# Linear attention and tree FFN on 8 cores: the feature map of the next tile's queries computed one tile earlier on VectorE

## The chip, the cores and the metric

The kernel runs on all 8 cores of one Trainium2 chip, each core with its own two of the 16 sequences and without any exchange between cores. The metric is the device time in microseconds of the slowest core. Engines are named as in the profile: PE is TensorE, PEld its weight loads, DVE is VectorE, ACT is ScalarE, SP is the queue that issues the x loads and the stores, POOL is GpSimd, which only issues the weight loads.

## The reference, cut to what matters

```python
xn = layernorm(x)                                  # x: (16, 2048, 1024)
# attention, 16 heads of 64
q = feature_map(xn @ Wq.T + bq); k = feature_map(xn @ Wk.T + bk); v = xn @ Wv.T + bv
# feature_map(z) = z + 1 where z > 0, exp(z) elsewhere
kv = einsum('bhnd,bhnm->bhdm', k, v)               # over one sequence
norm = max(einsum('bhnd,bhd->bhn', q, k.sum(n)), 1e-6)
attn = (einsum('bhnd,bhdm->bhnm', q, kv) / norm) @ Wo.T + bo
# FFN: 8 binary trees of 255 nodes, WIDTH = 2040
logits = xn @ W_in.T + b_in
# from the root down, the sign of a node's logit picks the child
masked = silu(logits) * (node lies on its tree's path)
out = x + attn + masked @ W_out.T
```

## The kernel before

A core has 32 tiles of 128 tokens (two sequences of 16 tiles), each 1024 wide. There are two stages, and all semaphores and the order on every engine are written out by hand: `em.wait(engine, events)` puts waits on an engine's queue, `em.sig` makes an instruction signal. An engine does what the program emits for it in the order in which it is emitted.

**Stage 1** (the loop at line 338, up to about 390 us) computes the layer norm's statistics, K and V of all tiles, and sums K^T V and K per sequence in PSUM, then evacuates them to `s_kvb` and `s_ksb`. The change leaves it alone.

**Stage 2** (the loop at line 636, `for t in range(NT)`) goes over the same 32 tiles again. PSUM holds two accumulators `p_acc` (tile t uses `p_acc[t % 2]`), one logits buffer `p_L` for half of the FFN's width, and `p_tr` for transposes. One round of the loop, for tile t and in part already for t+1:

- TensorE computes Q of tile t+1 (`emit_qmm`, L460 and L462) and phase 0 of its logits, the first half of the width (`emit_logits`, L479, with the bias in L484).
- VectorE computes the feature map of tile t's Q, in two halves of 512 columns (`emit_phiq_half`): L535 combines `p_acc` and the exponential in `s_scr2` into `s_phiq`, L540 multiplies by `s_ksb`, L544 sums per head, L552 and L556 make the reciprocal, L560 writes the normalized `s_qp`. Six instructions a half.
- VectorE multiplies the path mask and the activations (`emit_mask_final`, L601 and L605) into `s_masked`.
- TensorE transposes `s_qp` (L655 for half 0, L660 for half 1), ScalarE copies it out (L665, L668), TensorE multiplies by `s_kvb` into `p_acc` (L675, L684), and ScalarE copies the result to `s_ap` (L691, L694).
- TensorE transposes `s_masked` (L699, L701), and ScalarE copies it to `s_mT` (L705, L707, L708).
- TensorE multiplies by Wo (L715, L717). Meanwhile VectorE adds the Q bias of tile t+1 in place (`emit_qbias`, L469), ScalarE computes the tanh of the phase 0 logits (`emit_ffn_tanh`, L492) and then `exp(-relu(-q))` in two instructions (`emit_echain`, L519 and L522).
- VectorE makes the decisions of tile t+1 from the tanh (L502, L506), then the activation (L513), which reads `p_L` for the last time and so frees it for phase 1, then the path mask level by level (`emit_mask_levels`, L574 and six times L586).
- TensorE transposes the normed x of tile t+2 (L267, copied out in L273) and multiplies by W_out (L744, 32 matmuls of 512 columns, two halves of 16).
- VectorE adds x to each half (L752, L756). SP stores the tile (L762) and, behind it, loads x of tile t+3 (L193); VectorE norms it (L201).
- TensorE computes phase 1 of the logits of tile t+1 (L479 again), ScalarE its tanh, VectorE its activation (L513). This L513 frees `p_L` for phase 0 of tile t+2.

Before the loop, `emit_...` calls do the same for tile 0. The waits that matter here are these: `emit_logits` waits for the tanh and the activation of the phase before (`war_Lp`); the transposes wait for `s_qp` half by half and for `s_masked`; the first phiq half waits for the exp:

```python
        if h5 == 0:
            em.wait("V", ev_e2_t, ev_qmm_t, war_scr.get("phiq"))
```

and the x load goes through SP behind the store, which waits for L756:

```python
        em.wait("Y", ev_fin)
        i = Y.dma_start(out=y_d[tok0:tok0 + 128, :], in_=s_out[buf])
        ev_prev_out[buf] = em.sig(i, f"so{buf}", 16)

        if t + 3 < NT:
            ev_x2 = emit_xload(NT + t + 3)
            ln_for_xnt = emit_ln(NT + t + 3, ev_x2)
```

Of the kernel before, what the change touches and what calls it, by code (L numbers as in the profile page):

```python
# [72 lines left out]
def build_nc():  # L73
# [189 lines left out]
    def emit_xnt(t, ev_xn, war_bank, p_dst):  # L263
        buf = t % 2
        em.wait("T", ev_xn, ev_ident, war_bank)
        for c in range(8):
            i = T.transpose(p_dst[:, 128 * c:128 * (c + 1)],  # L267
                            s_xn[buf][:, 128 * c:128 * (c + 1)], s_ident)
        ev_tr = em.sig(i, "st")
        war_xn[buf] = ev_tr  # L270
        war_ln[buf] = ev_tr
        em.wait("S", ev_tr, war_xnt[buf])
        i = S.copy(s_xnt[buf], p_dst[:, 0:1024])  # L273
        ev = em.sig(i, "ss")
        return ev, ev_tr
# [62 lines left out]
    for t in range(NT):  # L338
# [50 lines left out]
        ev_e2 = em.sig(i, "ss")  # L389
# [28 lines left out]
        if t + 4 < NT:  # L418
# [17 lines left out]
             for i in range(2)]  # L436
# [9 lines left out]
    war_scr = {"scr2": em.war.get(("scr2",)),  # L446
               "phiq": em.war.get(("sq",))}
# [81 lines left out]
    def emit_phiq_half(t, h5, ev_e2_t, ev_qmm_t):
        acc = p_acc[t % 2]  # L530
        bb = t // TPB
        hc = 512 * h5
        if h5 == 0:
            em.wait("V", ev_e2_t, ev_qmm_t, war_scr.get("phiq"))
        i = V.scalar_tensor_tensor(s_phiq[:, hc:hc + 512], acc[:, hc:hc + 512],  # L535
                                   0.0, s_scr2[:, hc:hc + 512],
                                   ALU.max, ALU.add)
        ev_phiq = em.sig(i, "sv")
        em.wait("V", ev_phiq, ksb_evac[bb], em.war.get(("scr1",)))
        i = V.tensor_tensor(s_scr1[:, hc:hc + 512], s_phiq[:, hc:hc + 512],  # L540
                            s_ksb[bb][:, hc:hc + 512], ALU.mult)
        ev_np = em.sig(i, "sv")
        em.wait("V", ev_np)
        i = V.reduce_sum(  # L544
            s_norm[:, 8 * h5:8 * h5 + 8].rearrange("p (h o) -> p h o", o=1),
            s_scr1[:, hc:hc + 512].rearrange("p (h d) -> p h d", h=8),
            axis=AX.X)
        ev_seg = em.sig(i, "sv")
        if h5 == 1:
            em.war[("scr1",)] = ev_seg  # L550
        em.wait("V", ev_seg)
        i = V.tensor_scalar(s_norm[:, 16 + 8 * h5:24 + 8 * h5],  # L552
                            s_norm[:, 8 * h5:8 * h5 + 8], EPS_AT, None, ALU.max)
        e = em.sig(i, "sv")
        em.wait("V", e)
        i = V.reciprocal(s_norm[:, 16 + 8 * h5:24 + 8 * h5],  # L556
                         s_norm[:, 16 + 8 * h5:24 + 8 * h5])
        ev_rn = em.sig(i, "sv")
        em.wait("V", ev_rn, war_scr.get("qp"))
        i = V.tensor_tensor(  # L560
            s_qp[:, hc:hc + 512].rearrange("p (h d) -> p h d", h=8),
            s_phiq[:, hc:hc + 512].rearrange("p (h d) -> p h d", h=8),
            rn_ap_h(h5), ALU.mult)
        ev_qp = em.sig(i, "sv")
        return ev_phiq, ev_qp

    def emit_mask_levels(t, dec_nd):
        pb = t % 2
        dnb = s_dn[pb]
        pstep = s_masked.ap[0][0]  # L570
        dnstep = dnb.ap[0][0]
        em.wait("V", *dec_nd)
        em.wait("V", war_scr.get("masked"))
        i = V.tensor_scalar(  # L574
            bass.AP(tensor=s_masked.tensor, offset=s_masked.offset + 8,
                    ap=[[pstep, 128], [8, 2], [1, 8]]),
            bass.AP(tensor=dnb.tensor, offset=dnb.offset,
                    ap=[[dnstep, 128], [1020, 2], [1, 8]]),
            0.5, None, ALU.mult)
        ev_m = em.sig(i, "sv")  # L580
        for d in range(1, DEPTH):
            sdd = PAR * 2**d
            o = PAR * (2**d - 1)
            o2 = PAR * (2**(d + 1) - 1)
            em.wait("V", ev_m)
            i = V.tensor_tensor(  # L586
                bass.AP(tensor=s_masked.tensor, offset=s_masked.offset + o2,
                        ap=[[pstep, 128], [sdd, 2], [1, sdd]]),
                bass.AP(tensor=s_masked.tensor, offset=s_masked.offset + o,
                        ap=[[pstep, 128], [0, 2], [1, sdd]]),  # L590
                bass.AP(tensor=dnb.tensor, offset=dnb.offset + o,
                        ap=[[dnstep, 128], [1020, 2], [1, sdd]]),
                ALU.mult)
            ev_m = em.sig(i, "sv")
        return ev_m

    def emit_mask_final(t, ev_lev, silu_evs):
# [28 lines left out]
    av2 = emit_ffn_acts(0, th2, 1)  # L626
    war_Lp = [th2, av2[0]]
    mlev0 = emit_mask_levels(0, av1[1:])
    xnTe_next, _ = emit_xnt(NT + 1, ln1, ev_xnTe0, p_tr)
    ev_x3 = emit_xload(NT + 2)  # L630
    ln_for_xnt = emit_ln(NT + 2, ev_x3)
    cur = dict(ev_e2=ev_e2_0, ev_qb=ev_qb0, mlev=mlev0,
               silu=[av1[0], av2[0]])
    war_trhi = None

    for t in range(NT):
# [5 lines left out]
        nxt = {}  # L642
# [1 line left out]
            nxt["ev_qmm"] = emit_qmm(t + 1, xnTe_next)  # L644
            nxt["_L1"] = emit_logits(t + 1, 0)

        ev_phiq0, ev_qp0 = emit_phiq_half(t, 0, cur["ev_e2"], cur["ev_qb"])
        ev_phiq1, ev_qp1 = emit_phiq_half(t, 1, None, None)
        ev_mk = emit_mask_final(t, cur["mlev"], cur["silu"])
        war_scr["scr2"] = ev_phiq1  # L650
        war_scr["phiq"] = ev_qp1

        em.wait("T", ev_qp0, xnTe_next)
        for c in range(4):
# [67 lines left out]
        if t + 1 < NT:  # L722
            nxt["ev_qb"] = emit_qbias(t + 1, nxt["ev_qmm"])
            nxt["_th1"] = emit_ffn_tanh(t + 1, nxt["_L1"], 0)
            nxt["ev_e2"] = emit_echain(t + 1, nxt["ev_qb"])

        if t + 1 < NT:
            av = emit_ffn_acts(t + 1, nxt["_th1"], 0)
# [40 lines left out]
        if t + 1 < NT:  # L769
            ev_L2n = emit_logits(t + 1, 1)  # L770
            th2 = emit_ffn_tanh(t + 1, ev_L2n, 1)
            av2 = emit_ffn_acts(t + 1, th2, 1)
# [3 lines left out]
        cur = nxt  # L776
# [46 lines left out]
```

How the kernel before makes its waits and increments, by code:

```python
    def wait(self, e, *evs):  # L57
        for ev in evs:
            if ev is None:
                continue
            s, v = ev
            if v <= self.seen[e][s]:
                continue
            self.eng[e].wait_ge(self.sems[s], v)
            self.seen[e][s] = v
# [1 line left out]
    def sig(self, inst, s, k=1):  # L67
        self.cnt[s] += k
        inst.then_inc(self.sems[s], k)
        return (s, self.cnt[s])
```

## Time and profile before

| | us |
|---|---|
| median of the timed runs (2) | 1381.67 (1380.64 to 1382.7) |
| the profiled execution, device time | 1382.13 |
| its span, first to last instruction of the slowest core | 1381.1 |
| spans of all cores | 1370.7 to 1381.1 |
| TensorE busy on that core | 1185.1 (86%) |
| VectorE busy | 709.2 (51%) |
| ScalarE busy | 472.5 (34%) |

Around the span lies about 1 us. A busy share is a mean over both stages and says nothing of who waits for whom; a wait or an idle time counts only where it lies on the chain that sets the end. The mean granted clock of TensorE is 0.897 of full speed on this core: 1.00 stands for 2.4 GHz, 0.50 for 1.2 GHz.

### The profile page before, as it was taken

Reading aid. Unit: us, or ns where it says so; the run is one execution under the profiler, and the core shown is the slowest. Engines: PE = TensorE matmul, PEld = TensorE weight load, DVE = VectorE, ACT = ScalarE, POOL = GpSimd, SP = SyncE. Lnnn points to the kernel's source line nnn. Section 1 sums busy time; section 2 is a strip of 40 time slices with the busy share of each in tenths; the row PEclk is TensorE's granted clock in tenths of the full one; section 3 lists DMA queues with packets and bytes.
Section 4 is the critical chain, followed back from the end, with each engine's and each line's share of the span. In section 5 each row is a group of like instructions: output and inputs, shape, how many; then the busy total and the mean of one; then the engine's idle time right before and its main releaser. Section 6 shows DMA issues by size and latency. Waiting matters only on the chain.

```text
span 1381.1 us, 17594 instructions; the slowest of 8 cores (1370.7 to 1381.1 us)
## 1 busy us (share of the span) xinstructions
PE 1185.1 (86%) x6602; PEld 558.0 (40%) x6602; DVE 709.2 (51%) x1230; ACT 472.5 (34%) x592; POOL 8.5 (1%) x15
## 2 busy tenths in 40 slices
PE   3788988889778999898889989988999889988996
PEld 0334434434324444444344444444444444434443
DVE  3455556555545554455554544555545444555453
ACT  1454555455313332222233322222333222223331
POOL 1000000000000000000000000000000000000000
PEclk9989899899878999999988999998889999998898
DMA  9990110211160000111000001100000011000000
GB/s 182 189 179 31 62 62 31 62 48 45 32 105 31 31 31 31 51 42 32 31 31 31 31 31 50 43 31 31 31 32 31 31 46 47 31 32 31 31 16 31
DMA packets 21602, 68.28 MB, mean 49 GB/s; under 512 B 2071, under 2 KB 2071, under 8 KB 21520
## 3 DMA queue, kind: packets, MB, share of 16 engines
q1 hardware_dynamic: 14112, 50.40, 11.1%
q0 software_dynamic: 7408, 16.76, 7.8%
q8 instruction: 54, 0.88, 0.3%
q14 instruction: 28, 0.23, 0.1%
HBM read 67.13 MB, written 16.78 MB: 61 GB/s over the span
## 4 chain that ended last, share of the span: by engine, by line
PE 52%; DVE 24%; DMA 12%; issue 6%; ACT 4%; DVEq 1%; SPq 1%; POOL 0%; ACTq 0%; POOLq 0%
PE p_acc L744 16%; DMA s_x<-x 9%; PE p_acc L715 5%; PE p_acc L717 5%; PE p_tr L699 4%; PE p_kq L370 4%; DVE s_scr L540 3%; DVE s_qp L560 3%; DVE s_norm L544 3%; PE p_kq L376 3%; DVE s_phiq L535 3%; DVE s_acts L513 3%; PE p_kq L346 3%; DMA s_wkv<-wvt 3%; PE p_v L370 2%
## 5 line engine op out<-in xcount | busy, mean ns | idle before, releaser
L479 PE MATMUL p_L<-s_win,s_xnt 128*128 128x510 bf16 x1024 | 234.1, 381 | 13.9 <-DVE s_acts L513 13.1
L744 PE MATMUL p_acc<-s_wkv,s_mT 128*128 128x512 bf16 (+1 forms) x1024 | 226.5, 379 | 0.0
L492 ACT ACTIVATE s_acts<-p_L 128x1020 bf16<-128x1020 f32 x64 | 66.3, 1036 | 314.3 <-PE p_L L484 314.3
L479 PEld LDWEIGHTS p_L<-s_win,s_xnt 128*128 128x128 bf16 x1024 | 98.0, 98 | 144.6 <-issue 31.2
L744 PEld LDWEIGHTS p_acc<-s_wkv,s_mT 128*128 128x128 bf16 (+1 forms) x1024 | 98.9, 98 | 114.0
L715 PE MATMUL p_acc<-s_wo,s_ap 128*128 128x512 bf16 x256 | 119.6, 467 | 0.0
L717 PE MATMUL p_acc<-s_wo,s_ap 128*128 128x512 bf16 x256 | 115.8, 453 | 0.0
L460 PE MATMUL p_acc<-s_wq,s_xnt 128*128 128x512 bf16 x256 | 98.7, 386 | 3.0 <-ACT s_xnt L273 3.0
L201 DVE TENSOR_SCALAR s_xn<-s_x,s_stats 128x1024 bf16<-128x1024 f32 x32 | 25.9, 812 | 146.0 <-DMA s_x<-x 146.0
L665 ACT COPY s_qpt<-p_tr 128x512 bf16<-128x512 bf16 x32 | 18.7, 585 | 234.8 <-PE p_tr L655 234.8
L462 PE MATMUL p_acc<-s_wq,s_xnt 128*128 128x512 bf16 x256 | 98.3, 384 | 0.0
L660 PE MATMUL p_tr<-s_ident,s_qp 128*128 128x128 bf16 x128 | 17.1, 280 | 86.1 <-DVE s_qp L560 86.1
L502 DVE TENSOR_SCALAR s_dn<-s_acts 128x1020 bf16<-128x1020 bf16 x32 | 13.7, 427 | 143.1 <-ACT s_acts L492 143.1
L513 DVE SCALAR_TENSOR_TENSOR s_acts<-s_acts,p_L 128x1020 bf16<-128x1020 bf16 x64 | 77.4, 1209 | 16.8 <-ACT s_acts L492 16.8
L346 PE MATMUL p_kq<-s_wkv,s_xnt 128*128 128x512 bf16 x344 | 82.2, 388 | 1.4 <-ACT s_xnt L273 1.4
L586 DVE TENSOR_TENSOR s_masked<-s_masked,s_dn 128x32 bf16<-128x32 bf16 (+2 forms) x192 | 64.1, 334 | 20.8 <-DVE s_masked L586 1.1
L273 ACT COPY s_xnt<-p_xnt 128x1024 bf16<-128x1024 bf16 x32 | 32.4, 1012 | 108.4 <-PE p_xnt L267 108.4
L756 DVE TENSOR_TENSOR s_out<-p_acc,s_x 128x512 f32<-128x512 f32 x32 | 22.1, 692 | 86.0 <-PE p_acc L744 86.0
L267 PE MATMUL p_xnt<-s_ident,s_xn 128*128 128x128 bf16 x256 | 24.0, 249 | 45.9 <-DVE s_xn L255 45.9
L699 PE MATMUL p_tr<-s_ident,s_masked 128*128 128x128 bf16 x480 | 55.7, 307 | 0.0
L370 PE MATMUL p_kq<-s_wkv,s_xnt 128*128 128x512 bf16 x168 | 52.4, 468 | 0.0
L346 PEld LDWEIGHTS p_kq<-s_wkv,s_xnt 128*128 128x128 bf16 x344 | 34.2, 100 | 44.0 <-issue 5.9
(119 smaller groups left out, 1567.1 us busy)
## 6 DMA issues: line engine op xcount, KB each, us to landing
s_x<-x SPq DMA_DIRECT2D x64, 512.0 KB, 4.3
y<-s_out SPq DMA_DIRECT2D x32, 512.0 KB, 2.9
s_win<-wint POOLq DMA_DIRECT2D x1, 4080.0 KB, 91.9
s_wkv<-woutt POOLq DMA_DIRECT2D x1, 3840.0 KB, 28.8
s_wkv<-wkt POOLq DMA_DIRECT2D x1, 2048.0 KB, 21.6
s_wkv<-wvt POOLq DMA_DIRECT2D x1, 2048.0 KB, 36.2
s_wq<-wqt POOLq DMA_DIRECT2D x1, 2048.0 KB, 48.2
s_wo<-wot POOLq DMA_DIRECT2D x1, 2048.0 KB, 64.1
```

The costliest lines, as they stand in the source:

```text
L346: i = T.matmul(bk, s_xnt[buf][:, 128 * c:128 * (c + 1)], s_wkv[:, 1024 * c + 512 * half:1024 * c + 512 * (half + 1)], start=(c == 0), stop ...
L370: i = T.matmul(BNK[r2], s_xnt[buf][:, 128 * c:128 * (c + 1)], s_wkv[:, 8192 + 1024 * c:8192 + 1024 * c + 512], start=(c == 0), stop=(c == 7))
L460: T.matmul(acc[:, 0:512], lhs, s_wq[:, 1024 * c:1024 * c + 512], start=(c == 0), stop=(c == 7))
L462: i = T.matmul(acc[:, 512:1024], lhs, s_wq[:, 1024 * c + 512:1024 * (c + 1)], start=(c == 0), stop=(c == 7))
L479: T.matmul(p_L[:, 512 * k4:512 * k4 + 510], lhs, s_win[:, WIDTH * c + 510 * kk:WIDTH * c + 510 * (kk + 1)], start=(c == 0), stop=False)
L492: i = S.activation(s_acts[pb][:, 1020 * phase:1020 * (phase + 1)].rearrange("p (b c) -> p b c", b=2), srcL, AF.Tanh, scale=0.5)
L513: i = V.scalar_tensor_tensor(sl, sl, 1.0, srcL, ALU.add, ALU.mult)
L586: i = V.tensor_tensor(bass.AP(tensor=s_masked.tensor, offset=s_masked.offset + o2, ap=[[pstep, 128], [sdd, 2], [1, sdd]]), bass.AP(tensor= ...
L699: i = T.transpose(p_tr[:, 128 * jc:128 * (jc + 1)], s_masked[:, 128 * jc:128 * (jc + 1)], s_ident)
L715: T.matmul(acc[:, 0:512], lhs, s_wo[:, 1024 * c:1024 * c + 512], start=(c == 0), stop=False)
L717: i = T.matmul(acc[:, 512:1024], lhs, s_wo[:, 1024 * c + 512:1024 * (c + 1)], start=(c == 0), stop=False)
L744: i = T.matmul(acc[:, 512 * half:512 * (half + 1)], lhs, s_wkv[0:kj, 1024 * j + 512 * half: 1024 * j + 512 * (half + 1)], start=False, sto ...
```

## The change

The two phiq halves move into a helper, `emit_phiq_pair`, which is called for tile t+1 in round t, right behind `emit_echain(t + 1, ...)`, instead of for tile t at the head of round t. For tile 0 it is called before the loop. The buffers stay as they are: `s_phiq`, `s_qp`, `s_scr2` and `s_norm` are still single, and the events that guard them are recorded in the helper. Nothing is computed differently.

```diff
+    def emit_phiq_pair(t, ev_e2, ev_qb):
+        ev_phiq0, ev_qp0 = emit_phiq_half(t, 0, ev_e2, ev_qb)
+        ev_phiq1, ev_qp1 = emit_phiq_half(t, 1, None, None)
+        war_scr["scr2"] = ev_phiq1
+        war_scr["phiq"] = ev_qp1
+        return {"phiq0": ev_phiq0, "qp0": ev_qp0,
+                "phiq1": ev_phiq1, "qp1": ev_qp1}
...
     mlev0 = emit_mask_levels(0, av1[1:])
+    phi0 = emit_phiq_pair(0, ev_e2_0, ev_qb0)
     xnTe_next, _ = emit_xnt(NT + 1, ln1, ev_xnTe0, p_tr)
...
-    cur = dict(ev_e2=ev_e2_0, ev_qb=ev_qb0, mlev=mlev0,
-               silu=[av1[0], av2[0]])
+    cur = dict(mlev=mlev0, silu=[av1[0], av2[0]], **phi0)
...
-        ev_phiq0, ev_qp0 = emit_phiq_half(t, 0, cur["ev_e2"], cur["ev_qb"])
-        ev_phiq1, ev_qp1 = emit_phiq_half(t, 1, None, None)
+        ev_phiq0 = cur["phiq0"]; ev_qp0 = cur["qp0"]
+        ev_phiq1 = cur["phiq1"]; ev_qp1 = cur["qp1"]
         ev_mk = emit_mask_final(t, cur["mlev"], cur["silu"])
-        war_scr["scr2"] = ev_phiq1
-        war_scr["phiq"] = ev_qp1
...
             nxt["ev_e2"] = emit_echain(t + 1, nxt["ev_qb"])
+            nxt.update(emit_phiq_pair(t + 1, nxt["ev_e2"], nxt["ev_qb"]))
```

On VectorE, in the middle of a round before, the Q bias of tile t+1 (L469, into `p_acc1`) is followed directly by the decisions and the activation of its phase 0 (L502 to L513, in `s_dn1` and `s_acts1`):

```order
618 L601 TENSOR_TENSOR s_masked<-s_acts0,s_masked 128x2032
619 L605 TENSOR_SCALAR s_masked<-s_acts0 128x8
620 L469 TENSOR_TENSOR p_acc1<-p_acc1,s_bq_b 128x1024
621 L502 TENSOR_SCALAR s_dn1<-s_acts1 128x1020
622 L506 TENSOR_SCALAR s_dn1<-s_acts1 128x1020
623 L513 SCALAR_TENSOR_TENSOR s_acts1<-s_acts1,p_L 128x1020
```

The same place now (the helper shifts line numbers from L567 on, so L601 is L609; of the twelve phiq instructions the first three and the last stand here):

```order
621 L469 TENSOR_TENSOR p_acc1<-p_acc1,s_bq_b 128x1024 [waits st]
622 L535 SCALAR_TENSOR_TENSOR s_phiq<-p_acc1,s_scr2 128x512 [waits ss,sv]
623 L540 TENSOR_TENSOR s_scr1<-s_phiq,s_ksb0 128x512 [waits sv]
624 L544 TENSOR_REDUCE s_norm<-s_scr1 128x8 [waits sv]
...
633 L560 TENSOR_TENSOR s_qp<-s_phiq,s_norm 128x512 [waits sv]
634 L502 TENSOR_SCALAR s_dn1<-s_acts1 128x1020
635 L506 TENSOR_SCALAR s_dn1<-s_acts1 128x1020
636 L513 SCALAR_TENSOR_TENSOR s_acts1<-s_acts1,p_L 128x1020
```

L535 now stands between L469 and L502 and waits there for ScalarE (`ss`), and L502 to L513 stand behind the last phiq instruction.

At the end of a round and the start of the next before, VectorE has the residual adds (L752, L756), the layer norm (L201), the activation of phase 1 (L513) and the feature map of the tile that comes next:

```order
602 L752 TENSOR_TENSOR s_out1<-p_acc1,s_x1 128x512
603 L756 TENSOR_TENSOR s_out1<-p_acc1,s_x1 128x512
604 L201 TENSOR_SCALAR s_xn0<-s_x0,s_stats 128x1024
605 L513 SCALAR_TENSOR_TENSOR s_acts0<-s_acts0,p_L 128x1020
606 L535 SCALAR_TENSOR_TENSOR s_phiq<-p_acc0,s_scr2 128x512
```

The same place now (L752 and L756 are L759 and L763):

```order
614 L759 TENSOR_TENSOR s_out1<-p_acc1,s_x1 128x512
615 L763 TENSOR_TENSOR s_out1<-p_acc1,s_x1 128x512
616 L201 TENSOR_SCALAR s_xn0<-s_x0,s_stats 128x1024
617 L513 SCALAR_TENSOR_TENSOR s_acts0<-s_acts0,p_L 128x1020
618 L609 TENSOR_TENSOR s_masked<-s_acts0,s_masked 128x2032
```

The phiq instructions are gone from between L513 and the final mask.

## Rows read from the trace of the kernel before

**Rows 1.** The page: span, and busy time of each engine with its share
```profile
span 1381.1 us, 17594 instructions; the slowest of 8 cores (1370.7 to 1381.1 us)
...
PE 1185.1 (86%) x6602; PEld 558.0 (40%) x6602; DVE 709.2 (51%) x1230; ACT 472.5 (34%) x592; POOL 8.5 (1%) x15
```

**Rows 2.** Waits: engine, line <- what it waited for: total us, times, longest
```profile
DVE s_xn L201 <- DMA s_x<-x: 146.0, 29, 6.3
...
DVE s_dn L502 <- ACT s_acts L492: 143.1, 32, 4.6
...
PE p_tr L660 <- DVE s_qp L560: 86.1, 32, 3.1
...
PE p_L L479 <- DVE s_acts L513: 13.1, 21, 3.3
```

**Rows 3.** Line L756: duration min/median/max in ns, first and last start
```profile
L756 DVE TENSOR_TENSOR s_out<-p_acc,s_x x32: 691/692/692, 429.6 to 1377.6; 128x512 f32<-128x512 f32 x32
```

**Rows 4.** Timeline of one tile, TensorE: start us, us, engine, line, operation
```profile
705.54 3.62 PE L479 MATMUL p_L<-s_win,s_xnt 128*128 128x510 bf16 x16
...
713.44 3.62 PE L479 MATMUL p_L<-s_win,s_xnt 128*128 128x510 bf16 x16 [0.19 <-DVE s_acts L513]
...
717.52 0.40 PE L655 MATMUL p_tr<-s_ident,s_qp 128*128 128x128 bf16 x4
...
722.55 1.78 PE L699 MATMUL p_tr<-s_ident,s_masked 128*128 128x128 bf16 x15
...
728.97 0.61 PE L267 MATMUL p_tr<-s_ident,s_xn 128*128 128x128 bf16 x8
```

**Rows 5.** The same timeline, VectorE (DVE) and ScalarE (ACT)
```profile
705.81 0.69 DVE L756 TENSOR_TENSOR s_out<-p_acc,s_x 128x512 f32<-128x512 f32 x1 [2.70 <-PE p_acc L744]
...
711.36 0.81 DVE L201 TENSOR_SCALAR s_xn<-s_x,s_stats 128x1024 bf16<-128x1024 f32 x1 [4.86 <-DMA s_x<-x]
...
712.09 1.21 DVE L513 SCALAR_TENSOR_TENSOR s_acts<-s_acts,p_L 128x1020 bf16<-128x1020 bf16 x1
...
713.21 0.69 DVE L535 SCALAR_TENSOR_TENSOR s_phiq<-p_acc,s_scr 128x512 f32<-128x512 f32 x1
...
718.01 0.58 ACT L665 COPY s_qpt<-p_tr 128x512 bf16<-128x512 bf16 x1 [7.20 <-PE p_tr L655]
...
720.35 1.21 DVE L601 TENSOR_TENSOR s_masked<-s_acts,s_masked 128x2032 bf16<-128x2032 bf16 x1
...
721.25 0.59 ACT L668 COPY s_qpt<-p_tr 128x512 bf16<-128x512 bf16 x1 [2.66 <-PE p_tr L660]
...
724.53 1.01 ACT L705 COPY s_mT<-p_tr 128x1024 bf16<-128x1024 bf16 x1 [1.24 <-PE p_tr L701]
...
726.40 1.05 ACT L492 ACTIVATE s_acts<-p_L 128x1020 bf16<-128x1020 f32 x1
...
727.62 0.43 DVE L502 TENSOR_SCALAR s_dn<-s_acts 128x1020 bf16<-128x1020 bf16 x1 [4.61 <-ACT s_acts L492]
...
728.30 1.21 DVE L513 SCALAR_TENSOR_TENSOR s_acts<-s_acts,p_L 128x1020 bf16<-128x1020 bf16 x1
...
728.46 1.06 ACT L522 ACTIVATE s_scr<-s_scr 128x1024 f32<-128x1024 f32 x1
...
729.70 2.52 DVE L586 TENSOR_TENSOR s_masked<-s_masked,s_dn 128x32 bf16<-128x32 bf16 x6
```

**Rows 6.** Chain that ended last: start us, us, what
```profile
729.58 6.93 PE p_acc L744 x32
```

**Rows 7.** Three stretches: busy us (instructions) by engine, PEclk, DMA share, GB/s
```profile
713.40:720.00 6.60, 4.48 (x22) 1.82 (x22) 5.56 (x12) 0.58 (x1) 0.00 (x0) 1.00 0.00 0
720.00:726.80 6.80, 5.96 (x43) 3.76 (x44) 2.90 (x4) 4.01 (x7) 0.00 (x0) 0.50 0.01 2
726.80:743.00 16.20, 16.20 (x81) 7.33 (x80) 6.22 (x14) 4.65 (x5) 0.00 (x0) 1.00 0.20 65
```

**Rows 8.** Timeline, the last tile's tanh of phase 0
```profile
1339.63 1.05 ACT L492 ACTIVATE s_acts<-p_L 128x1020 bf16<-128x1020 f32 x1
```

## The prediction

> **What bounds the kernel now.** The page comes first. The slowest core's span is 1381.1 us, TensorE is busy for 86% of it and VectorE for 51% [rows 1]. That reads like a TensorE-bound kernel, so the next view is the waits. Four recur once a tile in the second stage [rows 2]: VectorE's L201 waits 146.0 us for the x load (29 times, 5.0 us each), L502 waits 143.1 us for ScalarE's tanh (32 times), TensorE's L660 waits 86.1 us for `s_qp` (32 times, 2.7 us each), and TensorE's L479 waits only 13.1 us for L513. L756 runs from 429.6 to 1377.6 us, 32 times [rows 3], so one tile takes (1377.6 - 429.6)/31 = 30.58 us. What I am after is which waits form the loop that closes once a tile.
>
> The timeline of one tile shows that loop, TensorE's part in [rows 4], the others' in [rows 5]. L756 starts at 705.81. Then L201 waits 4.86 us for the x load that SP issued behind the output store, L513 follows at 712.09, the two phiq halves run from 713.21 to 720.35, and L660 can start only behind them, some 2.7 us after L655 (717.52, 0.40 us) was done. From there TensorE runs the attention, the mask transposes (L699, 722.55), Wo and the 32 matmuls of L744 (6.93 us, from 729.58 [rows 6]), and L756 comes again. So the phiq halves, 720.35 - 713.21 = 7.14 us, lie on the loop, partly beside L479 (713.44 to 717.5) and partly in a TensorE hole of some 2.7 us. The granted clock pays for that hole: it is 1.00 (2.4 GHz) from 713.4 to 720.0, 0.50 (1.2 GHz) from 720.0 to 726.8, behind the hole, and 1.00 after it [rows 7]. The 6.8 us at half speed hold L699 and the first Wo matmuls.
>
> **What the change moves.** No instruction is added or removed. On VectorE the twelve phiq instructions of tile t+1 go from behind L513 of phase 1 to directly behind L469. There they wait for L522 (the exp), and L502, L506, L513 of phase 0, the seven mask instructions, both residual adds, the store, the next x load (issued by SP behind the store), L201 and L513 of phase 1 all queue behind them. On TensorE, ScalarE and SP no order changes.
>
> What it removes: L655, L660 and the attention no longer wait for `s_qp`; that is the 2.7 us hole, and with it the reason for the half clock there. L601 follows L513 directly, so `s_masked` is ready before TensorE asks for it.
>
> What it adds I get by walking the new loop, with T0 as the start of L492 of phase 0, 726.40 in the trace. L492 stands behind L708 on ScalarE, which the change leaves alone.
> - L492 to the end of L522: 728.46 + 1.06 - 726.40 = 3.12 us [rows 5]; 0.17 us for the signal (L492 ended at 727.45, L502 began at 727.62). The pair starts at T0 + 3.3.
> - The pair, 7.14 us: T0 + 10.4.
> - L502, L506, L513: from 727.62 to 728.30 + 1.21, 1.89 us: T0 + 12.3. This L513 frees `p_L`. TensorE was ready for it at 705.54 in its own tile, 0.27 us before L756, which is T0 + 9.9 with L744's end at about 736.3 [rows 4, 6]. A hole of at least 2.6 us opens in front of L479 of phase 1.
> - L574 and L586: L586 ends at 729.70 + 2.52 = 732.22, 2.71 us after L513: T0 + 15.0.
> - The two residual adds now run back to back, 2 x 0.69 us [rows 3]: T0 + 16.4. Before, L756 ended at about T0 + 10.9.
> - The x load's wait, 4.86 us: L201 at T0 + 21.3; L201 to L513 is 0.73 us, L513 1.21, 0.14 to TensorE: L479 of phase 0 starts at T0 + 23.4. TensorE was ready at 12.5 + 4.1 (phase 1 and bias) + 3.5 (the 16 matmuls of L460 and L462 at the pace of L744, 6.93/32 us each) = T0 + 20.1. Second hole, 3.3 us.
> - L479 to L655: 717.52 - 713.44 = 4.08 us [rows 4]: T0 + 27.4.
> - L655 to L665 0.49 us, the two copies back to back 1.17 us, from L668's end to L699 722.55 - 721.84 = 0.71 us: L699 at T0 + 29.8.
> - L699 to L705 is 1.98 us at 1.2 GHz. At 2.4 GHz the eight transposes of L267 take 0.61 us against 1.78 us for fifteen of L699 at half clock, so I take 1.2 us for this step: 1.2 to 2.0.
> - L705 to L492: 726.40 - 724.53 = 1.87 us. The loop closes at T0 + 32.9 (full clock) to T0 + 33.7.
>
> So the new loop is 2.3 to 3.1 us longer than 30.58. The store and load transfers are no slower than before; they are asked for later.
>
> One cost has no row of before: what the clock does behind the two new holes. The nearest rows are the hole of 2.7 us, behind which 6.8 us ran at half clock [rows 7]. From below: the half clock falls on L479 of phase 1 and L460/L462, which have 3.3 us of slack, and costs nothing. From above: it falls on all of L479 of phase 0, which is on the loop; 6.8 us at half speed do 3.4 us of work, so it costs 3.4 us. The two holes compete: when the first slows TensorE down, the second shrinks. I take about 0.6 us a tile, nearer the lower end, since the holes are of the same size as the one of before and only the second's slow stretch costs anything. That makes 33.5 us a tile, 2.9 more.
>
> The Trainium skill speaks here too (TensorE: Matmul & The Clock Gate, section "HAM oscillation — how this bites in real kernels"): a wait that recurs every tile makes the clock fall every tile, and the throttled time costs half of itself. The trace agrees for the hole of before, 0.50 in 720.0 to 726.8. By that rule alone the second hole would cost the upper end, which is rival B.
>
> The first and last tiles differ. Loads stop three tiles before the end, so the walked loop holds for 29 of the 31 steps. In the last tile nothing stands between L513 of phase 1 and L601. Its L492 starts at 1339.63 [rows 8] and L756 at 1377.6, 38.0 us. Now: 12.5 + 4.1 + about 3.7 (tanh, L513, L601) = 20.3 to L699, then 729.58 - 722.55 = 7.0 less up to 1.5 for the clock to L744, then 7.0: 33 to 34.3 us. I take 4 us off, 7 at most. The step before it comes out even: a load no longer delays it, but its phase 0 is late by 2.6 us. Phase 1 of the kernel (keys and values) and the weight loads are untouched.
>
> Sum: 29 x 2.9 = 84, less 4, is 80 us. The profiled execution took 1382.13 us, so 1462; against the median of 1381.67 that is the same within half a microsecond. A measurement can tell about 2% (28 us) from no change.
>
> **Rivals.**
> - A, the forecast: 32.9 to 34.6 us a tile. From 29 x 2.3 - 7 = 60 to 29 x 4.0 - 4 = 112 us more, 1442 to 1494. The upper end gives half of the clock's 3.4 us to the loop. For it: each step is a row, and VectorE's slack is gone because the pair stands behind a wait. 0.83.
> - B, the half clock covers L479 of phase 0 in every tile: 32.9 + 3.4 = 36.3, 29 x 5.7 - 4 = 161, 1543 us. For it: a hole of the right length directly in front. Against it: the slow stretch of the first hole fills the second. 0.07.
> - C, faster: the pair hides in VectorE's 49% idle time, so the hole and the half clock are simply gone. This decides at T0 + 9.9: if L513 of phase 0 is done by then, L479 of phase 1 starts on time. I count 12.3, so 2.4 us would have to be missing. Then the loop is 4.86 + 0.73 + 1.35 + 4.08 + 2.37 (to L699) + 4.9 (L699 to L744 at full clock) + 6.93 + 0.8 = 26.0 us, and 31 x 4.6 = 142 us less, 1240. It would need VectorE to pass the waiting pair and take L502 first. Against it: behind L201's wait of 4.86 us no VectorE instruction starts [rows 5]. 0.04.
> - D, no change: the steps behind the pair overlap by 2 to 3 us more than I count, the lost hole pays for the new one, and the time stays within 28 us of 1382. It needs the tile to grow by less than 1 us. 0.06.
>
> The Trainium skill has a rule that decides against C (same page, section "Architectural detail: the array is 16× 32×32, not 1× 128×128"): the vector engine takes its queue strictly in order. The trace agrees, by L201's 4.86 us.
>
> **How the numbers follow.** The predicted time is A's, 1462 us. The range 1438 to 1502 holds A with a few us on each side and leaves out B, C and D, together a little under 0.2. Slower by over 2% is A and B with a bit of doubt, 0.91; within 2% 0.06; faster by over 2% 0.03.
>
> **What would show it.** Right: L660's wait for `s_qp` gone; L479's wait for L513 up from 13 us to about 31 x 2.6 + 29 x 3.3, some 175 us; L535 waiting 2 to 6 us for L522; the wait in front of L752 and L756 gone, since VectorE comes late and not TensorE; L201 still at about 4.9 us; L756 some 33.5 us apart; granted clock 1.00 at L699. Wrong: if L513 of phase 0 ends within 10 us of L492, if the x load's wait shrinks, or if L756 stays under 31.5 us apart, then the walk is wrong at that step. If it is over 35 apart, the clock was taken too low.

## The result and the profile after

The changed kernel takes 1448.99 us (median of 11 runs) against 1382.08 us (median of 10 runs beside it). The ratio is 1.0479, with a 95% interval of 1.0458 to 1.0500: 4.8% slower, some 66 us. Where a median and a ratio below do not fit together, as in e3, the ratio counts, since it leaves disturbed runs out. The prediction was 1462 us, range 1438 to 1502, slower with a chance of 0.91.

The page of the changed kernel, to be read beside [rows 1]:

```profile
span 1446.2 us, 17625 instructions; the slowest of 8 cores (1437.0 to 1446.2 us)
...
PE 1190.7 (82%) x6602; PEld 533.6 (37%) x6602; DVE 707.2 (49%) x1230; ACT 466.4 (32%) x592; POOL 8.5 (1%) x15
```

Hardly any engine has more work than before: VectorE is busy for 707.2 us against 709.2, ScalarE for 466.4 against 472.5, and TensorE's 1190.7 us are 5.6 more than 1185.1, for the same 6602 matmuls. The loss is nearly all waiting. The waits of the changed kernel (total us, times, longest) stand against [rows 2]:

```profile
DVE s_phiq L535 <- ACT s_scr L522: 308.6, 31, 11.5
...
DVE s_xn L201 <- DMA s_x<-x: 145.6, 29, 6.2
PE p_L L479 <- DVE s_masked L582: 114.8, 31, 4.1
...
PE p_L L479 <- DVE s_acts L513: 40.2, 28, 4.3
```

L660's wait for `s_qp` (86.1 us before) is gone from the list. In its place TensorE waits in front of L479 twice a tile: 114.8/31 = 3.7 us for phase 1 (the first hole) and 40.2/28 = 1.4 us for phase 0 (the second hole), 155 us in all where it had been 13. The profile puts the first of these down to L582, but L582 is the instruction behind L513, and both signal on VectorE's one counter; in the timeline below L513 ends at 765.81 and L479 starts at 765.96. The wait is for L513. L535's new wait of 10 us a tile is mostly VectorE with nothing to do: it arrives early now and stands there until the exp is done.

The timeline of one tile, to be read beside [rows 4, 5]; its T0 is 753.43:

```profile
748.35 0.40 PE L661 MATMUL p_tr<-s_ident,s_qp 128*128 128x128 bf16 x4
...
750.40 1.01 PE L705 MATMUL p_tr<-s_ident,s_masked 128*128 128x128 bf16 x15
...
753.43 1.06 ACT L492 ACTIVATE s_acts<-p_L 128x1020 bf16<-128x1020 f32 x1
...
756.72 0.69 DVE L535 SCALAR_TENSOR_TENSOR s_phiq<-p_acc,s_scr 128x512 f32<-128x512 f32 x1 [9.84 <-ACT s_scr L522]
...
763.93 0.42 DVE L502 TENSOR_SCALAR s_dn<-s_acts 128x1020 bf16<-128x1020 bf16 x1
...
764.60 1.21 DVE L513 SCALAR_TENSOR_TENSOR s_acts<-s_acts,p_L 128x1020 bf16<-128x1020 bf16 x1
...
765.96 3.62 PE L479 MATMUL p_L<-s_win,s_xnt 128*128 128x510 bf16 x16 [3.68 <-DVE s_masked L582]
...
769.04 0.68 DVE L763 TENSOR_TENSOR s_out<-p_acc,s_x 128x512 f32<-128x512 f32 x1
...
774.60 0.81 DVE L201 TENSOR_SCALAR s_xn<-s_x,s_stats 128x1024 bf16<-128x1024 f32 x1 [4.88 <-DMA s_x<-x]
...
776.68 5.30 PE L479 MATMUL p_L<-s_win,s_xnt 128*128 128x510 bf16 x16 [3.02 <-DVE s_acts L513]
```

This is the walked loop, step by step:

| step | predicted | measured |
|---|---|---|
| the pair starts (L535) | T0 + 3.3 | T0 + 3.29 |
| it ends (L502 starts) | 10.4 | 10.50 |
| L513 of phase 0 ends | 12.3 | 12.38 |
| the residual adds end (L763) | 16.4 | 16.29 |
| L201 starts | 21.3 | 21.17 |
| L479 of phase 0 starts | 23.4 | 23.25 |
| L661 (L655 before) to the next T0 | 5.4 to 6.2 | 5.08 |

Each tile is one instruction of L763 (duration in ns, first and last start), as in [rows 3]:

```profile
L763 DVE TENSOR_TENSOR s_out<-p_acc,s_x x32: 681/682/691, 441.4 to 1442.7; 128x512 f32<-128x512 f32 x32
```

(1442.7 - 441.4)/31 = 32.30 us a tile against 30.58. Core by core and tile by tile the steps are uneven: 32.2 to 32.5 us in most tiles, called ordinary below, and 33 to 36 in some, the long ones. The clock shows in both kinds. Three stretches of a tile of the ordinary kind, columns as in [rows 7]:

```profile
722.60:733.30 10.70, 7.16 (x37) 3.12 (x34) 7.99 (x16) 2.23 (x3) 0.00 (x0) 1.00 0.01 2
733.30:738.50 5.20, 5.07 (x16) 1.87 (x16) 3.27 (x9) 0.00 (x0) 0.00 (x0) 0.68 0.09 35
738.50:766.00 27.50, 21.59 (x134) 10.23 (x134) 12.56 (x21) 8.97 (x12) 0.00 (x0) 1.00 0.10 32
```

The stretch of L705 and Wo is at 2.4 GHz now (1.00). The half clock has moved behind the new hole, 733.3 to 738.5, where L479 of phase 1 runs with slack behind it. The longer kind is the tile above that ends with L479 at 776.68: there the half clock lies on L479 of phase 0, which takes 5.30 us for its matmuls instead of 3.62, and this tile lasts 34.1 us. The next one has a late x load on top of it and lasts 35.2:

```profile
809.95 0.81 DVE L201 TENSOR_SCALAR s_xn<-s_x,s_stats 128x1024 bf16<-128x1024 f32 x1 [6.14 <-DMA s_x<-x]
...
812.03 5.14 PE L479 MATMUL p_L<-s_win,s_xnt 128*128 128x510 bf16 x16 [4.27 <-DVE s_acts L513]
```

How common the two are can be counted over the 29 full steps of all 8 cores, 232 in all. L479 of phase 0 was slow (over 4.5 us) in 30 of them, mostly by 1.3 to 1.7 us, which is 0.23 us on the mean of all steps. L201 waited over 5.5 us for its load in 24. In 197 steps the half clock lay on L479 of phase 1 alone, and there the median step, without late loads, is 32.4 us.

### The profile page after: what moved, and what is told of

Its sections match the earlier page's. It is cut to its first block, busy times and chain, and to the rows that moved or that the text cites. A ratio compares the mean times of both kernels' runs of the same rounds, so it can differ in the third digit from the quotient of the medians.

```text
span 1446.2 us, 17625 instructions; the slowest of 8 cores (1437.0 to 1446.2 us)
## 1 busy us (share of the span) xinstructions
PE 1190.7 (82%) x6602; PEld 533.6 (37%) x6602; DVE 707.2 (49%) x1230; ACT 466.4 (32%) x592; POOL 8.5 (1%) x15
## 3 DMA queue, kind: packets, MB, share of 16 engines
q1 hardware_dynamic: 14112, 50.40, 10.4%
## 4 chain that ended last, share of the span: by engine, by line
PE 34%; DVE 28%; issue 12%; ACT 12%; DMA 11%; DVEq 1%; SPq 1%; POOL 0%; ACTq 0%; POOLq 0%
PE p_L L479 10%; DMA s_x<-x 8%; PE p_kq L370 3%; DVE s_scr L540 3%; DVE s_norm L544 3%; DVE s_qp L560 3%; PE p_kq L376 3%; DVE s_phiq L535 3%; DVE s_masked L594 3%; DVE s_acts L513 3%; PE p_kq L346 3%; DMA s_wkv<-wvt 3%; ACT s_scr L522 2%; PE p_tr L705 2%; ACT s_acts L492 2%
## 5 line engine op out<-in xcount | busy, mean ns | idle before, releaser
L479 PE MATMUL p_L<-s_win,s_xnt 128*128 128x510 bf16 x1024 | 296.5, 454 | 155.1 <-DVE s_masked L582 114.8
L479 PEld LDWEIGHTS p_L<-s_win,s_xnt 128*128 128x128 bf16 x1024 | 111.7, 113 | 339.5 <-issue 270.1
L535 DVE SCALAR_TENSOR_TENSOR s_phiq<-p_acc,s_scr 128x512 f32<-128x512 f32 x64 | 44.0, 688 | 308.6 <-ACT s_scr L522 308.6
L721 PE MATMUL p_acc<-s_wo,s_ap 128*128 128x512 bf16 x256 | 98.4, 384 | 0.0
L723 PE MATMUL p_acc<-s_wo,s_ap 128*128 128x512 bf16 x256 | 98.3, 384 | 0.0
L201 DVE TENSOR_SCALAR s_xn<-s_x,s_stats 128x1024 bf16<-128x1024 f32 x32 | 25.9, 812 | 145.6 <-DMA s_x<-x 145.6
L346 PE MATMUL p_kq<-s_wkv,s_xnt 128*128 128x512 bf16 x344 | 88.6, 411 | 1.4 <-ACT s_xnt L273 1.4
L513 DVE SCALAR_TENSOR_TENSOR s_acts<-s_acts,p_L 128x1020 bf16<-128x1020 bf16 x64 | 77.5, 1211 | 12.7 <-ACT s_acts L492 12.7
L273 ACT COPY s_xnt<-p_xnt 128x1024 bf16<-128x1024 bf16 x32 | 32.4, 1013 | 108.8 <-PE p_xnt L267 108.8
L346 PEld LDWEIGHTS p_kq<-s_wkv,s_xnt 128*128 128x128 bf16 x344 | 35.7, 104 | 48.8 <-issue 26.9
L370 PE MATMUL p_kq<-s_wkv,s_xnt 128*128 128x512 bf16 x168 | 52.8, 471 | 0.0
L560 DVE TENSOR_TENSOR s_qp<-s_phiq,s_norm 128x512 bf16<-128x512 f32 x64 | 44.3, 693 | 8.8 <-DVE s_norm L556 5.4
L540 DVE TENSOR_TENSOR s_scr<-s_phiq,s_ksb 128x512 f32<-128x512 f32 x64 | 44.3, 692 | 7.0 <-DVE s_phiq L535 0.5
L544 DVE TENSOR_REDUCE s_norm<-s_scr 128x8 f32<-128x512 f32 x64 | 43.9, 686 | 6.9 <-DVE s_scr L540 0.5
```

Of the source, the lines that this page charges most:

```text
L346: i = T.matmul(bk, s_xnt[buf][:, 128 * c:128 * (c + 1)], s_wkv[:, 1024 * c + 512 * half:1024 * c + 512 * (half + 1)], start=(c == 0), stop ...
L370: i = T.matmul(BNK[r2], s_xnt[buf][:, 128 * c:128 * (c + 1)], s_wkv[:, 8192 + 1024 * c:8192 + 1024 * c + 512], start=(c == 0), stop=(c == 7))
L479: T.matmul(p_L[:, 512 * k4:512 * k4 + 510], lhs, s_win[:, WIDTH * c + 510 * kk:WIDTH * c + 510 * (kk + 1)], start=(c == 0), stop=False)
L513: i = V.scalar_tensor_tensor(sl, sl, 1.0, srcL, ALU.add, ALU.mult)
L721: T.matmul(acc[:, 0:512], lhs, s_wo[:, 1024 * c:1024 * c + 512], start=(c == 0), stop=False)
L723: i = T.matmul(acc[:, 512:1024], lhs, s_wo[:, 1024 * c + 512:1024 * (c + 1)], start=(c == 0), stop=False)
```

## The experiments

Two questions were open: does the loss sit in VectorE's queue order, through L513 of phase 0, the residual adds and the x load, or in the TensorE holes and their clock; and how much of it is the clock. Each row gives the ratio to the kernel before, which was run again beside each group of experiments, with its interval, and the mean distance of the second residual add on the slowest core, first to last start over 31.

| run | edit | ratio | us a tile |
|---|---|---|---|
| before | | 1 | 30.58 |
| after | | 1.0479 (1.0458 to 1.0500) | 32.30 |
| e1 | pair behind the mask levels | 1.0156 (1.0114 to 1.0197) | 31.2 |
| e2 | after, early x load | 1.0039 (1.0025 to 1.0052) | 30.6 |
| e3 | before, early x load | 0.9472 (0.9453 to 0.9492) | 28.2 |
| e4 | after, one more instruction in the pair | 1.0587 (1.0569 to 1.0606) | 33.0 |
| e5 | pair split | 0.9130 (0.9109 to 0.9152) | 26.8 |
| e6 | pair split, early x load | 0.8818 (0.8802 to 0.8833) | 25.3 |
| e7 | e2, hole filled | 0.9681 (0.9663 to 0.9699) | 29.0 |
| e8 | after, once more | 1.0441 (1.0419 to 1.0464) | 32.4 |
| e9 | after, both holes filled | 1.0433 (1.0363 to 1.0504) | 32.4 |
| e10 | after, exp ahead of tanh | 1.0267 (1.0210 to 1.0324) | 31.6 |

### e1: the pair behind the mask levels

```diff
-            nxt.update(emit_phiq_pair(t + 1, nxt["ev_e2"], nxt["ev_qb"]))
...
             nxt["mlev"] = emit_mask_levels(t + 1, av[1:])
+            nxt.update(emit_phiq_pair(t + 1, nxt["ev_e2"], nxt["ev_qb"]))
```

> The changed kernel with the pair moved from in front of the decisions to behind the mask levels, still in front of the residual adds. Theory (queue order: each step behind the pair in VectorE's order is late by it, and the loop closes through the x load): L513 of phase 0 is on time again, L479 of phase 1 no longer waits. The pair starts at T0 + 5.8 (end of the mask levels) and not behind the exp at T0 + 3.3, ends at 13.0, L756 ends at 14.4 instead of 16.3, so the tile shortens by 1.9 us, 29 times: about 55 us less than the changed kernel, 1394 us, ratio to before 1.005 to 1.015; the wait in front of L479 of phase 0 stays at 3 us or more. Rival (the new hole in front of L479 of phase 1, 3.7 us a tile, is itself the cost): that hole goes in all tiles and the time falls to or below before, 1340 to 1380 us.

Measured: 1400.03 us. The first hole is gone, L479 waits for L513 only in phase 0:

```profile
PE p_L L479 <- DVE s_acts L513: 91.2, 30, 4.6
```

91.2/30 = 3.0 us. The tiles in which L479 of phase 0 runs at full clock take 30.1 us, 32.3 - 2.2, and others up to 34 or 35. So the hole in front of phase 1 was not the cost by itself: without it the kernel is still 1.6% slower than before (less than the 2% that counts as a change, but the interval leaves out 1), since the residual adds still wait for the pair, and the x load for them. The rival's 1340 to 1380 us is out, the queue order stands. The expectation had left the clock out: with the first hole gone, L479 of phase 0 is slow in 120 of the 232 full steps and not in 30, which is 1.0 us on the mean of all steps where the changed kernel has 0.23. The walk without it shortened by 2.2 us and not 1.9, so that only 6 us of this show in the time.

### e2 and e3: the x load issued early

```diff
         nxt = {}
+        if t + 3 < NT:
+            ev_x2 = emit_xload(NT + t + 3)
         if t + 1 < NT:
...
         if t + 3 < NT:
-            ev_x2 = emit_xload(NT + t + 3)
             ln_for_xnt = emit_ln(NT + t + 3, ev_x2)
```

e2 makes this edit in the changed kernel, e3 in the one before. The load is asked for one store earlier: in e2's timeline SP issues it at 744.74, right behind the store of the tile before (744.35).

> The changed kernel with the x load of tile t+3 issued at the head of round t instead of behind the store; the pair stays where the change put it. Theory (the loop closes through residual adds, store, x load, L201, L513): the wait of 5 us in front of L201 goes; L513 of phase 1 then waits for the tanh of phase 1, which ends at T0 + 17.9 by the rows, so it ends at 19.2 instead of 23.1, and TensorE, which has Q until about T0 + 20, no longer waits in front of phase 0. The tile shortens by about 3 us: 1360 us, ratio to before 0.975 to 0.99. Rival (the load is beside the loop and the time is set by L513 of phase 0 alone): within 1% of the changed kernel, 1440 to 1455 us.

Measured: 1385.83 us. The rival, that the load is beside the loop, is out: the early load gives back 63 us. But 26 us of what the theory expected are missing, and the ratio lies outside the expected 0.975 to 0.99. The hole in front of phase 0 is gone, and the trace shows what took its place (timeline of e2):

```profile
740.52 5.12 PE L479 MATMUL p_L<-s_win,s_xnt 128*128 128x510 bf16 x16 [3.66 <-DVE s_masked L582]
...
749.56 3.62 PE L479 MATMUL p_L<-s_win,s_xnt 128*128 128x510 bf16 x16
```

and its stretch around the first of them:

```profile
740.40:745.60 5.20, 5.08 (x17) 1.92 (x18) 3.98 (x10) 0.00 (x0) 0.00 (x0) 0.69 0.09 35
```

L479 of phase 1 starts behind the hole that is left (3.66 us) and takes 5.12 us. With no second hole behind it, the 1.5 us that it loses at half clock would be on the loop in every tile. The tiles of this trace take 30.7 us; without that loss they would take 29.2, near the 29.3 (32.3 less 3) of the expectation, which had left the clock out. e7 puts this to the test.

> The kernel before with the same early x load, the pair where it was. Theory: L513 of phase 1 is held by L201 for only about 1.2 us beyond the end of its tanh (712.09 against 710.9), so the tile shortens by about 1.2 us: 1382 - 35 = 1347 us, ratio 0.97 to 0.98; L660 still waits 2.7 us or a little less for s_qp. Rival (the loop of before closes through TensorE alone and the load is hidden): ratio 0.995 or more.

Measured: 1307.02 us in the profiled execution. Right in sign and twice the size. The hole at L660 (now L662) shrank from 2.7 to 62.3/32 = 1.9 us:

```profile
PE p_tr L662 <- DVE s_qp L560: 62.3, 32, 3.0
```

and with it the half clock: the mean granted clock from 430 to 1300 us is 0.95 in this trace against 0.90 before. Two neighbouring tiles of e3 tell the order and the clock apart:

```profile
708.60:735.70 27.10, 24.78 (x150) 11.70 (x149) 15.76 (x29) 9.06 (x12) 0.00 (x0) 1.00 0.13 40
735.70:765.50 29.80, 27.71 (x150) 13.37 (x149) 15.84 (x29) 9.26 (x12) 0.00 (x0) 0.89 0.12 36
```

and the tile of [rows 4, 5] in the kernel before:

```profile
705.80:736.60 30.80, 27.69 (x150) 13.21 (x149) 15.86 (x30) 9.25 (x12) 0.00 (x0) 0.89 0.11 35
```

At the same clock, 0.89, the early load shortens the tile by 1.0 us, near the 1.2 expected. A tile without any half clock is another 2.7 us shorter. Of the 29 full steps of this core 13 have none (27.1 to 27.3 us), 8 have 3.4 us of it (28.3 to 28.6) and 8 have 6.8 us (29.7 to 29.8), where the kernel before has 6.8 us in most tiles. So of the 2.5 us that the mean full step became shorter (30.7 to 28.2), some 1.0 are the order and 1.5 the clock. The load behind its store was costing the kernel before 5% already, more than half of it by way of the clock.

### e4: one more instruction in the pair

```diff
         ev_np = em.sig(i, "sv")
+        if h5 == 1:
+            em.wait("V", ev_np)
+            i = V.tensor_tensor(s_scr1[:, hc:hc + 512], s_phiq[:, hc:hc + 512],
+                                s_ksb[bb][:, hc:hc + 512], ALU.mult)
+            ev_np = em.sig(i, "sv")
```

> The changed kernel with one redundant VectorE instruction more in half 1 of the pair: L540's product is written a second time, the same 128x512 float32 values, 0.69 us and 0.1 for the signal. Theory (the pair is on the loop with its whole length): 31 times 0.8 us, 25 us more than the changed kernel, 1474 us, ratio to before about 1.066. Rival (the holes and the clock set the time and VectorE has slack between them): no more than 8 us over the changed kernel.

Measured: 1461.17 us, 12 us over the changed kernel's 1448.99; by the ratios, (1.0587 - 1.0479) x 1382 = 15 us. Half or a little more of the 25 us that were expected, and 1.5 to 1.9 times the 8 us that the rival allows. In the ordinary tiles the whole instruction is there (32.9 to 33.2 us against 32.2 to 32.4). The mean over the full steps of the 8 cores rises less, from 32.8 to 33.4, because L479 of phase 0 is slow in 4 of the 232 steps and not in 30. The pair's length is on the loop; why longer holes brought fewer slow phases 0 is open.

### e5 and e6: the pair split

```diff
-            nxt.update(emit_phiq_pair(t + 1, nxt["ev_e2"], nxt["ev_qb"]))
...
             nxt["mlev"] = emit_mask_levels(t + 1, av[1:])
+            nxt["phiq0"], nxt["qp0"] = emit_phiq_half(
+                t + 1, 0, nxt["ev_e2"], nxt["ev_qb"])
...
         ev_prev_out[buf] = em.sig(i, f"so{buf}", 16)
+        if t + 1 < NT:
+            nxt["phiq1"], nxt["qp1"] = emit_phiq_half(t + 1, 1, None, None)
+            war_scr["scr2"] = nxt["phiq1"]
+            war_scr["phiq"] = nxt["qp1"]
```

e6 adds the early load of e2.

> The changed kernel with the pair cut in two: half 0 behind the mask levels, half 1 behind the residual adds, in front of L201, where VectorE waits 4.9 us for the x load anyway; the load stays behind the store. Theory: half 0 runs from T0 + 5.8 to 9.4, in time for L756 at about T0 + 10, and half 1 (3.6 us) fits into the load's wait. L513 of phase 0 is on time, s_qp is ready before L655, nothing new is on the loop, and with no hole over 1.5 us the clock stays at 1.00: the tile closes at 4.9 + 0.7 + 1.4 (L756 to L479 of phase 0) + 4.1 + 5.1 + 10.8 = 27.0 us. 1382 - 29 x 3.6 - 8 = about 1270 us, ratio 0.915 to 0.93. Rival (any place of the pair ahead of the residual adds costs its length downstream): like the pair behind the mask levels less half, 1375 us or more.

Measured: 1260.42 us, ratio 0.9130, a little better than the 0.915 to 0.93 expected. Most tiles are 26.5 to 26.9 us, 27.0 expected. The instructions are those of the changed kernel; only where half 0 and half 1 stand differs, and that is worth 13.5 points of ratio. L201's wait has shrunk to 41.5/29 = 1.4 us, since half 1 runs while the load is under way (waits of e5):

```profile
DVE s_xn L201 <- DMA s_x<-x: 41.5, 29, 3.0
...
PE p_L L479 <- DVE s_acts L513: 41.4, 30, 3.3
```

The 1.4 us a tile (41.4/30) that TensorE still waits in front of phase 0 were in the expectation. Against the kernel before the gain is not order alone: by the tiles of e3, the half clock that is gone is worth up to 2.7 us of the 3.8 us a tile. This is an estimate from e3; it was not measured apart here.

> The same with the x load of tile t+3 issued at the head of round t as well. Theory: half 1 runs directly behind L756, T0 + 10.8 to 14.4, L201 follows without a wait, L513 of phase 1 ends at about T0 + 16.4 when TensorE has just finished Q: TensorE is then without holes, 4.1 + 3.45 + 4.1 + 3.0 + 3.45 + 0.45 + 6.93 = 25.5 us a tile: 1382 - 29 x 5.1 - 8 = 1226 us, ratio 0.885 to 0.905. Rival (the loop still closes through VectorE and the load is beside it once the pair is split): within 1% of the split alone.

Measured: 1218.11 us, ratio 0.8818, better than both kernels and than the 0.885 to 0.905 expected. The page of e6:

```profile
span 1215.7 us, 17597 instructions; the slowest of 8 cores (1210.6 to 1215.7 us)
...
PE 1105.1 (91%) x6602; PEld 519.1 (43%) x6602; DVE 703.5 (58%) x1230; ACT 465.4 (38%) x592; POOL 8.5 (1%) x15
```

and what is left of L479's wait for L513, once in the whole run:

```profile
PE p_L L479 <- DVE s_acts L513: 3.3, 1, 3.3
```

The tile is 25.4 us in nearly all of the 31 steps, 25.5 expected from the sum of TensorE's own work, and the clock stays up (430 to 1190 us):

```profile
430.00:1190.00 760.00, 739.38 (x4421) 350.94 (x4419) 465.34 (x863) 267.82 (x359) 0.00 (x0) 1.00 0.12 40
```

TensorE is busy for 739 of 760 us here. This is the kernel that the page of before seemed to show.

### e7 and e9: TensorE kept busy in the holes

```diff
         if t + 1 < NT:
+            em.wait("T", nxt.get("xnTe_next", ev_mTe0))
+            for c in range(48):
+                T.transpose(p_tr[:, 128 * (c % 8):128 * (c % 8 + 1)],
+                            s_ident, s_ident)
             ev_L2n = emit_logits(t + 1, 1)
```

e7 has this and the early load; e9 has this in the changed kernel, and the same 48 transposes behind `emit_qmm` as well.

> The changed kernel with the early x load (1386 us) and 48 idle-time transposes of the identity into the unused low half of p_tr between L744 and L479 of phase 1 in every tile, 2.7 us of TensorE work in a hole of 3.7 us; they produce nothing that is read. Theory (the missing 26 us of that run against the 1360 expected are the half clock behind the hole: L479 of phase 1 takes 5.1 us and not 3.6, and behind it TensorE has no slack): L479 of phase 1 runs at clock 1.00, the tile falls from 30.7 to about 29.2 us, 1386 - 31 x 1.5 = 1340 us, ratio to before 0.965 to 0.975. Rival (the clock costs nothing and another wait sets the tile): no faster than 1380 us, or slower by part of the added 2.7 us a tile.

Measured: 1336.76 us, ratio 0.9681. A kernel with 48 needless transposes a tile is 49 us faster than the same without them. The timeline of e7:

```profile
747.25 2.84 PE L780 MATMUL p_tr<-s_ident 128*128 128x128 bf16 x48
...
751.08 3.62 PE L479 MATMUL p_L<-s_win,s_xnt 128*128 128x510 bf16 x16 [0.99 <-DVE s_masked L582]
```

L479 of phase 1 takes 3.62 us again and not 5.12, and the tiles are 29.2 us, as expected. So in e2 the clock cost 1.5 us in each tile.

The Trainium skill (TensorE: Matmul & The Clock Gate, section "HAM oscillation — how this bites in real kernels") puts the cost of such a recurring wait at half of the throttled time. The traces agree where the slow work is on the loop: in e2 a mean clock of 0.69 over 5.2 us means 3.2 us at half clock, half of that is 1.6 us, and L479 lost 1.5. It does not hold where slack follows: the changed kernel's ordinary tiles take 32.4 us with the slow stretch on phase 1, and those of e9 take 32.4 us without any.

> The changed kernel once more, beside these. Theory: 1443 to 1450 us. Its tiles: 32.2 to 32.5 us where the half clock falls on TensorE work with slack, 33 to 34.5 where it falls on L479 of phase 0, as in its profile; a rival by which the spread comes from that execution alone would have all tiles within 0.3 us of each other.

Measured: 1441.71 to 1447.12 us in three of its executions, 1461.77 in the profiled one, ratio 1.0441. The two longest cores of the profiled one came late out of stage 1: their granted clock was 0.83 over the first 390 us, and their first L763 starts at 451.8 and 451.6 us. The tiles are again 32.2 to 32.5 us with some of 33 to 36, and L479 of phase 0 is slow in 31 of the 232 full steps; the spread does not come from one execution.

> The changed kernel with 48 transposes of the identity (2.7 us of TensorE work that nothing reads) in each of its two holes, in front of L479 of phase 1 and of phase 0. Theory (walk of 32.3 us plus the half clock where it falls on the loop, 0.4 to 0.5 us a tile on average): the granted clock stays at 1.00 in every tile, all tiles take 32.2 to 32.4 us, and the time falls by 29 x 0.4 = 12 us against the changed kernel, 1430 to 1438 us, ratio 1.035 to 1.041. Rival (the clock is worth much more, as in rival B of the prediction): 1400 us or less. Second rival (the added work delays TensorE): 1445 us or more.

Measured: 1442.6 us, over the 1430 to 1438 expected. The ratio, 1.0433, has an interval (1.0363 to 1.0504) that holds both the expected value and the changed kernel's. The clock did what was expected, 1.00 from 440 to 1370 us:

```profile
440.00:1370.00 930.00, 860.49 (x6901) 484.80 (x6898) 445.56 (x817) 253.37 (x341) 0.00 (x0) 1.00 0.10 33
```

but the long tiles did not all go. In this trace some ten tiles in the middle of the stage take 33 to 36 us, and where I looked the x load was late, with one L479 at half clock behind it:

```profile
996.36 0.81 DVE L201 TENSOR_SCALAR s_xn<-s_x,s_stats 128x1024 bf16<-128x1024 f32 x1 [6.64 <-DMA s_x<-x]
...
998.44 5.29 PE L479 MATMUL p_L<-s_win,s_xnt 128*128 128x510 bf16 x16 [2.10 <-DVE s_acts L513]
```

Counted over the 232 full steps, L479 of phase 0 is slow in 4 and not in 30, so the filling did take the clock's cost away (0.23 us a step became 0.03). But L201 waited over 5.5 us in 62 steps and not in 24, and its mean wait rose from 4.99 to 5.25 us, which takes it back. The mean step stayed at 32.9 against 32.8 us. Whether the filling or something else in this execution made the loads late is open: e10, run beside it without filling, has late loads in 18 steps and a mean wait of 4.90 us. One thing is settled: rival B's 3.4 us a tile is not there.

### e10: the exp ahead of the tanh

```diff
-            nxt["_th1"] = emit_ffn_tanh(t + 1, nxt["_L1"], 0)
             nxt["ev_e2"] = emit_echain(t + 1, nxt["ev_qb"])
+            nxt["_th1"] = emit_ffn_tanh(t + 1, nxt["_L1"], 0)
```

> The changed kernel with ScalarE's exp of tile t+1 (L519, L522) emitted ahead of the tanh of phase 0 (L492). Theory (the pair's wait for the exp is on the loop, T0 to T0 + 3.3 counts in full): the exp ends one instruction earlier, 1.0 us, L513 of phase 0 and all behind it are 1.0 us earlier: tile 31.3 us at full clock, 29 us less, 1410 to 1425 us, ratio 1.02 to 1.032. Rival (what costs is only the length of the pair, or L502's own wait for the tanh): within 5 us of the changed kernel.

Measured: 1421.73 us, ratio 1.0267, 27 us less than the changed kernel. The timeline of e10:

```profile
751.31 1.06 ACT L519 ACTIVATE s_scr<-p_acc 128x1024 f32<-128x1024 f32 x1
752.46 1.06 ACT L522 ACTIVATE s_scr<-s_scr 128x1024 f32<-128x1024 f32 x1
...
753.69 0.69 DVE L535 SCALAR_TENSOR_TENSOR s_phiq<-p_acc,s_scr 128x512 f32<-128x512 f32 x1 [10.59 <-ACT s_scr L522]
```

L535 starts 2.38 us behind ScalarE's first instruction instead of 3.29, and most tiles are 31.2 to 31.5 us, a microsecond shorter. The wait for the exp is on the loop like the pair itself, and it can be bought back by order alone.

## Why the prediction was right, and where its size was off

The mechanism was the one forecast. **What it removes** came as said: L660's wait is gone, and L705 and Wo run at full clock. **What it adds** came as walked, each start up to L479 of phase 0 within 0.2 us. The two holes are there, 3.7 us (2.6 "at least" was said) and 1.4 us on average in front of phase 0 (3.3 was said). The first is larger because the walk left TensorE's readiness at T0 + 9.9, as before, although Wo now runs at full clock: L479 starts at T0 + 12.53 behind a hole of 3.68, so TensorE was ready at T0 + 8.9. That costs nothing, since the loop runs through L513. The second is smaller because L479 of phase 1 is slowed by the clock, and it shrinks as the prediction's bound from below had it.

The predicted 1462 us is 13 us over the median. The size of one term, the full steps, carries it. The 29 full steps were priced at 2.9 us each over the kernel before and measured 2.1: on the profiled cores, without the last two steps, 32.83 against 30.72 us. Of the 0.8 us, 0.36 is the step from L655 to the next T0, 5.44 predicted at full clock and 5.08 measured; 0.15 is the rest of the walk up to L479; and 0.14 is the base, since 30.58 is a mean that takes in the two short last steps, while 30.72 is the mean of the 29. The clock term was taken as 0.6 and is smaller: on the profiled core L479 of phase 0 was slow in 4 of the 29 steps, 6.3 us in all or 0.22 us a step. A part of this 0.4 is given back by the x load's wait, priced at 4.86 us and measured as 145.6/29 = 5.02, and by some 0.1 us of spread in the ordinary tiles.

Against that, some 6 us were not foreseen: the profiled execution reached its first L763 at 441.4 us against 429.6. Of these 11.8 us, 5.4 are the new loop's later residual adds (T0 + 16.3 against T0 + 10.9), which the last tile gives back, and the rest lies in stage 1, where the granted clock was 0.86 over the first 390 us in this execution and 0.90 before. As the stage is the same in both kernels, this belongs to the execution and not to the change; for the profiled execution it brought the time nearer to the forecast, and that is luck. The ends, "4 us off", were nearly right: the last two steps take 49.1 us against 57.2, less the 5.4 at the start, which is 2.7 off. They are divided otherwise than was said: the last but one takes 29.2 us against 27.9 and not the same, the last 19.9 against 29.4.

**Rival A** was it. **B** (half clock on all of phase 0 in every tile) is ruled out by the tiles, most of which take 32.2 to 32.5 us, and by e9. Its price was too high as well: where phase 0 was slow it mostly lost 1.3 to 1.7 us and not 3.4, since the slow stretch there was 3.4 us long (5.30 us at a mean clock of 0.68) and not the 6.8 us of before. **C** (hidden in VectorE's idle time) was wrong for this place of the pair, and its point of decision, T0 + 9.9 for L513 of phase 0, was the right one to watch. Its price was nearly right too: most tiles of e5 take 26.5 to 26.9 us and those of e6 25.4, against C's 26.0. VectorE does have the idle time; it lies behind the mask levels and in the x load's wait, and not where the change put the work. **D** did not come about: nothing behind the pair overlapped.

Of "what would show it": the wait in front of the residual adds is gone; L479's waits came to 155 us, 175 forecast; L201 stayed at 5.0 us; L763 is 32.3 us apart, 33.5 forecast and 31.5 named as the limit. L535's wait was put at 2 to 6 us and is 10, since `s_masked` and the Q bias are done earlier than I counted; it costs nothing beyond the exp's end.

## What to carry to other kernels

In this kernel, work that was moved ahead in VectorE's queue made everything late that it was moved past. So list those instructions, see which of them frees a buffer or releases a transfer, and put the work behind these. A pair of instruction groups can be cut so that each part fits an idle stretch (3.6 us under a load of 4.9 us); here the same twelve instructions are worth +4.8% in one place and -8.7% in two others. A load whose buffer has long been free should not be issued behind a store that waits.

## What the runs showed that I had not expected

Filling an idle stretch of TensorE with 2.8 us of useless transposes made the kernel faster by 3.6 points of ratio (e2 to e7), because the matmuls behind it ran at 2.4 GHz and not partly at 1.2. The same filling in the changed kernel, where slack follows the first hole, gave nothing that could be told from zero (e9): it took away the slow phases 0, 0.2 us a step, and the loads came later by as much. And a store in front of a load cost the kernel before 5% (e3), twice what its 1.2 us in the timeline say: behind the shorter hole (1.8 us in most tiles against 2.7), 13 of 29 tiles had no half clock at all.
